# A binary convolution's correction as two half-width matmuls instead of one full-width matmul

### Which function is being tuned?

```python
out  = sign(x + bias0)
out1 = conv3x3(out, binarize(w0))               # binarize(w) = mean|w| * sign(w)
out2 = conv3x3(shift4(out, 1), binarize(w1))    # four channel groups rolled by +-1 in rows or columns
out3 = conv3x3(shift4(out, 3), binarize(w2))
s = out1 + out2 + out3
y = prelu(bn(s) + x + bias1) + bias2
# then: Haar transform, 1x1 fusion, spatial and channel attention, 1x1 projection, inverse Haar, + y
```

### Which lines change?

The correction of a tile becomes two matmuls of 128x64: the first with the left half of `npack`'s columns into the bank's upper 64 partitions, the second with the right half into the lower 64. Both read all of `qb`'s tile. One signal goes out, with the second matmul.

```diff
             def correct(p, n):
 
                 pe.wait_ge(s_q, STEPS * p + n + 1)
-                nc.tensor.matmul(cv[:, n % RING, 0:TN], npack[:, :], qb[:, n, :], start=False, stop=True,
-                                 skip_group_check=True).then_inc(s_cor, 1)
+                for f in range(2):
+                    one = nc.tensor.matmul(cv[f * C:(f + 1) * C, n % RING, 0:TN], npack[:, f * C:(f + 1) * C],
+                                           qb[:, n, :], start=False, stop=True, skip_group_check=True)
+                one.then_inc(s_cor, 1)
```

### Where does the old version spend its time?

One profiled execution on the slowest core, in us unless ns is written; L12 is line 12 of the kernel. 1 busy time (PEld: TensorE's weight loads), 2 busy tenths in 40 slices (PEclk: granted clock), 3 DMA queues, 4 the chain that ended last, 5 costly groups with the idle time before them and its releaser, 6 DMA issues. The chain is left out here.

```text
span 642.0 us, 11982 instructions
## 1 busy us (share of the span) xinstructions
PE 538.9 (84%) x4168; PEld 299.2 (47%) x4168; DVE 526.8 (82%) x605; ACT 418.4 (65%) x678; POOL 153.9 (24%) x78
## 2 busy tenths in 40 slices
PE   0478789899988879898989899898989898896860
PEld 0234445555554545454545544554545545454430
DVE  2456677798998977799898998987998989879576
ACT  5335667576777657585867777675858677666540
POOL 3000003222131333212132333332122333332231
PEclk9979889798999979798999999997989999898966
DMA  8986764795877767695877878686858778642244
GB/s 231 188 143 105 162 102 98 120 216 117 182 165 152 193 106 194 119 198 121 171 182 140 203 114 208 113 227 113 194 132 163 182 129 210 102 116 51 51 101 100
DMA packets 82564, 94.90 MB, mean 148 GB/s; under 512 B 66434, under 2 KB 66822, under 8 KB 82536
## 3 DMA queue, kind: packets, MB, share of 16 engines
q1 hardware_dynamic: 82536, 94.53, 69.8%
HBM read 27.98 MB, written 25.69 MB: 84 GB/s over the span
## 5 line engine op out<-in xcount | busy, mean ns | idle before, releaser
L833 PE MATMUL cv<-planes,wl 128*64 128x392 f16 x2304 | 236.8, 350 | 60.0 <-DMA planes<-planes 37.9
L387 POOL TENSOR_TENSOR half<-band 128x784 f32<-128x784 f32 x62 | 148.8, 2421 | 474.7 <-ACT band L429 474.7
L833 PEld LDWEIGHTS cv<-planes,wl 128*64 128x64 f16 x2304 | 123.2, 113 | 170.0 <-issue 63.8
L676 DVE SCALAR_TENSOR_TENSOR xin<-cv,scale,xin 128x392 f32<-128x392 f32 x192 | 117.4, 620 | 76.1 <-PE cv L841 75.4
L494 ACT ACTIVATE qb<-cv 128x392 f16<-128x392 f32 x192 | 92.6, 493 | 66.0 <-PE cv L833 65.9
L896 PE MATMUL lb<-spa,wp 128*128 128x392 f32 x256 | 111.0, 533 | 2.5 <-ACT spa L522 1.4
L685 DVE SCALAR_TENSOR_TENSOR xin<-qb,bscale,xin 128x1568 f32<-128x1568 f16 x48 | 106.0, 2209 | 0.5 <-ACT qb L494 0.5
L429 ACT ACTIVATE band<-lb,bias,inv 128x392 f32<-128x392 f32 x128 | 84.9, 678 | 24.9 <-PE lb L896 24.8
L857 PE MATMUL lb<-zed,wf 128*128 128x392 f32 x240 | 93.8, 534 | 0.0
L410 ACT ACTIVATE sgn<-xin,pr 128x1568 f16<-128x1568 f32 x32 | 51.2, 1600 | 28.6 <-DMA xin<-in_x 23.3
L857 PEld LDWEIGHTS lb<-zed,wf 128*128 128x128 f32 x240 | 47.8, 201 | 37.0 <-issue 32.3
(11 more groups left out here) (86 smaller groups left out, 344.1 us busy)
## 6 DMA issues: line engine op xcount, KB each, us to landing
xin<-in_x SPq DMA_DIRECT2D x64, 392.0 KB, 6.4
out<-res SPq DMA_DIRECT2D x64, 392.0 KB, 4.7
planes<-pk SPq DMA_DIRECT2D x64, 210.0 KB, 3.6
planes<-planes SPq DMA_DIRECT2D x32, 420.0 KB, 4.8
planes<-wrap SPq DMA_DIRECT2D x128, 49.0 KB, 3.7
planes<-planes SPq DMA_DIRECT2D x32, 103.1 KB, 3.0
planes<-planes SPq DMA_DIRECT2D x32, 99.4 KB, 4.1
zed<-in_wnat SPq DMA_DIRECT2D x1, 864.0 KB, 9.5
```

Of the source, the lines that this page charges most:

```text
L387: nc.gpsimd.tensor_tensor(half[:, i, k, :, :], band[:, i, 0::2, :], band[:, i, 1::2, :], (ALU.add, ALU.subtract)[k]).then_inc(s_half, 1)
L676: nc.vector.scalar_tensor_tensor(out=tile_rows(xin, pp, 0, t), in0=cv[:, n % RING, 0:TN], scalar=scale[:, v:v + 1], in1=tile_rows(xin, pp, ...
L833: one = nc.tensor.matmul(cv[f * C:(f + 1) * C, bank, 0:TN].rearrange("p (r w) -> p r w", w=W), wl[:, v, k, :], pl[:, row:row + TR, col:col ...
```

### How fast was the old version?

| what | value |
|---|---|
| time, median of 3 runs (lowest to highest) | 639.79 us (637.37 to 641.26) |
| the profiled execution: its own time, its span | 643.8 us, 642.0 us |
| mean granted clock of TensorE in the span | 0.932 |
| TensorE matmuls busy | 538.9 us (84%), 4168 |
| TensorE weight loads busy | 299.2 us (47%) |
| VectorE busy | 526.8 us (82%) |
| ScalarE busy | 418.4 us (65%) |
| conv matmuls, 2304 | 236.8 us busy, 60.0 us idle before them |
| corrections, 192 | 59.8 us busy, 354 ns mean |
| `add_a` on VectorE, 192 | 117.4 us busy, 76.1 us idle before, most of it until a correction |

### What happened to the run time?

Slower: a run takes 1.9% more time than it did.

The kernel takes 652.1 us (median of six runs, 645.7 to 657.9) against 638.6 us (637.2 to 645.9) before: a ratio of 1.0187, 95% interval 1.0141 to 1.0233. By the ratio it is slower by about 12 us. Ratios here leave out runs more than 1.5% above the fastest of the same kernel; medians and ranges hold all runs. The traced execution of the change is the fastest of its runs, and that of the kernel before (643.8 us) lies near the upper end of its own, so the two spans, 643.9 and 642.0 us, lie closer than the medians. The traces are therefore used for distances and waits, and the totals come from the runs.

A forecast was written before the change was run, and what follows sets the result against it. TensorE and VectorE were taken to alternate as the limit. Net +0.3 us in some 14 periods gave 4 us of TensorE work, partly absorbed to +1.5 us: 639.8 + 1.5 = about 641 us, range 633 to 649.

The forecast's parts named there:

- The streaming of a pair: At every correction: two half-width matmuls run side by side and cost what one full-width matmul cost, 0.17 us.
- The switches: On TensorE, between half and full width: 0.12 and 0.09 us each way, net +0.3 us in each of some 14 full periods.
- The added side: Where corrections stand between full-width matmuls, the change adds both width switches at three places: 0.6 us a period.
- The removed side: Both switches go where two corrections stand between conv tiles, about one behind the spatial filter: some 0.3 us a period.
- The corrections at an edge: The other corrections, at an edge: the width switch only changes sides, so no net time was counted.
- The step that failed: VectorE's waits and transfers absorb part of 4 us of added TensorE work, leaving +1.5 us for the kernel.
- The strongest slower way in the prediction: Second half starts 0.08 us late; with the added switch, 59 VectorE waits grow 0.2 us each; slower by over 1%: 0.25.

### Why was the prediction wrong?

The prediction was 641 us, no change, with 633 to 649; measured were 652 and, in a second set of runs, 654.

The streaming of a pair. It was said that the two halves run side by side, so that a pair costs what one full-width matmul cost. This held: two corrections between conv tiles went from 0.44 us to 0.33, with four matmuls in place of two.

The switches. It was said that changing between half and full width costs 0.09 to 0.12 us, that the change moves such switches from beside the conv tiles to steps 4, 5 and 7, and that the net is +0.3 us a period. Kind, places and sign held, the size did not: +0.58 us was measured. The added side was 0.79 us in place of 0.6: a full-width fp32 matmul behind a half-width one also takes about 0.1 us longer (the fusion 3.00 us in place of 2.90, a projection ahead of a conv tile 0.85 in place of 0.75), and the projection's first weight load, which started 0.16 us ahead of it, now starts with it. The removed side gave 0.55 us at steps 1 and 10 in place of 0.3. The corrections at an edge, which were to cost nothing, cost 0.35 us together.

The step that failed: "VectorE's waits and transfers absorb part of it, and the switches that go lie where VectorE waits: I count +1.5 us." Absorption was taken as a share of the total, with gains set against losses, and no term stood for the granted clock. In these runs gains and losses do not offset each other. With the pairs only where they take switches away or leave their number as it was, TensorE had 0.20 us a period less to do and the kernel took 643.1 us against 640.4, no gain. With the pairs only between full-width matmuls it took 650.4 us (two runs at 646, two at 655), about the whole loss.

The main cause of the slower time, as far as the runs show it, is the added TensorE time at step 4, where the corrections of tiles 1 and 2 now stand as half-width pairs between the small channel matmuls and the full-width fusion: 0.20 us a period. With only these two tiles put back to full width, the kernel with pairs between full-width matmuls took 643.5 us in place of 650.4, a ratio of 1.003 (0.999 to 1.007) to the kernel before; two of its ten runs took 651 and 652 us. Half width as such is not needed: with full-width corrections and eight full-width single-column matmuls ahead of those of tiles 1, 3 and 5 the kernel took 653.2 us. A single half-width column at the same three places added as much TensorE time in all as the change, 0.58 us a period, but only 0.12 us at step 4, and took 641.3 us. No run had the pairs at step 4 alone, so it is not shown that the time there is enough without that at steps 5 and 7.

What stays open is why 0.20 us there, about 3 us in 14 periods, costs 7 us and more. Step 4 follows TensorE's wait for the transfer of the plane shifted by one, and the granted clock often falls to its lower level, 1.2 GHz, just there, 8 to 9 us into a period. In eleven traced periods the kernel before had two such falls and took 392.5 us, the change in its second trace five and 404.7 us, and its periods of full clock were no longer than before (34.20 us against 34.33): that growth lies in periods in which the clock fell. The kernel with the eight added matmuls had four and took 404.1 us, six others at most three and 388 to 399 us. Among them is the first trace of the change, with two, the fastest of its runs at 645.7 us; but among these others the count does not order the times.

The mean clock does not set the time. With pairs at tiles 3, 5 and 6 alone it was 0.933 and the kernel took 643.5 us; with the change it was 0.930 and the kernel took 652.1. When TensorE's waits at steps 3 and 10 were filled with idle matmuls, it rose to 0.949 with the change and 0.960 without, and the times were 653.1 and 635.1 us: the gap widened from 12 to 18 us. In the traces of that pair five of eleven periods against one had a fall, all at step 4, and these made about 10 of the 14.2 us by which the eleven were longer. Falls at step 4 are thus the likely link, which no run isolates.

The strongest slower way in the prediction, 652 us, gave the time by luck, not the mechanism: it let each of VectorE's 59 waits for a correction grow by 0.2 us, 12 us in all. From 120 to 560 us these waits grew by 5.0 us, from 44.9 to 49.9. Measured were growth at tiles 4 and 5 (0.70 to 0.80 us, 0.20 to 0.52) and a shorter wait at tile 11 (0.79 to 0.56 us), and the longer waits at tiles 4 to 6 alone, with step 4 as before, cost 2 to 3 us, within the uncertainty of none.

### What carries over to other kernels?

Matching a small matmul's tile width to one neighbour only moves the switch to the other neighbour: count the switches by the order in which the program issues, and price both sides, the switch itself and the weight load that no longer runs ahead. Don't net saved against added time on an engine with waits: ask for each place on its own what a delay there does, and try half of the places alone. Where a kernel's run times spread by a per cent or two, one trace against one trace tells little of the total: here the two traced runs differed by 2 us and the medians by 13.6. Ask also what the engine's clock does behind a wait: here the periods in which it fell carried the growth.

### What did the runs show of the hardware?

A change of width costs time at three places. With one half-width correction between two projections, the correction took 0.12 to 0.13 us more to the next start, the projection ahead of it 0.1 us more, and the full-width fp32 projection behind it another 0.1 us.

Matmuls whose result nobody reads, put into TensorE's waits, raised the mean granted clock of the kernel before from 0.934 to 0.960 and cut its time by 1.3% (0.4 to 2.1%); with half-width corrections they raised the clock to 0.949 and no time was gained, 653.1 us against 652.1 and 654.2. The Trainium skill, on the page "TensorE: Matmul & The Clock Gate", section "HAM oscillation — how this bites in real kernels", describes how a wait between groups of matmuls brings the lower clock back; the trace agrees, with one period of eleven with a fall in place of four in the kernel before.
